# The down projection of a fused attention and FFN kernel: sixteen blocks in three passes, or seven products of half-size blocks

**Trace summary.** One profiled execution on the slowest core, in us unless ns is written; L12 is line 12 of the kernel. 1 busy time (PEld: TensorE's weight loads), 2 busy tenths in 40 slices (PEclk: granted clock), 3 DMA queues, 4 the chain that ended last, 5 costly groups with the idle time before them and its releaser, 6 DMA issues.

```text
span 2037.7 us, 29091 instructions
## 1 busy us (share of the span) xinstructions
PE 1998.2 (98%) x9800; PEld 1677.5 (82%) x9800; DVE 1224.3 (60%) x1818; ACT 913.2 (45%) x2218; POOL 653.4 (32%) x601
## 2 busy tenths in 40 slices
PE   8999999999999999999999999999999999999999
PEld 6888888888888888888888878777888888888877
DVE  7767776776776864545543655574544545444455
ACT  4873683586387443333333434343333333233334
POOL 2440441242244554544542201023454454300000
PEclk9999999999999999999999999999999999999999
DMA  5225215324424222212213576763222222256676
GB/s 199 82 91 191 90 49 210 118 58 161 143 60 173 89 83 93 92 62 93 93 62 127 188 253 189 239 207 104 82 93 75 79 93 79 87 171 207 209 237 220
DMA packets 90634, 266.49 MB, mean 131 GB/s; under 512 B 11184, under 2 KB 37296, under 8 KB 85168
## 3 DMA queue, kind: packets, MB, share of 16 engines
q1 hardware_dynamic: 90256, 264.81, 38.8%
q10 hardware_dynamic: 288, 0.52, 0.1%
HBM read 221.25 MB, written 39.32 MB: 128 GB/s over the span
## 4 chain that ended last, share of the span: by engine, by line
PE 87%; DVE 7%; ACT 4%; issue 1%; DMA 0%; DVEq 0%; SPq 0%; ACTq 0%
PE ps L1507 27%; PE ps L1508 27%; PE ps L1509 27%; ACT pb L787 2%; PE ps L1557 2%; PE ps L1549 1%; PE ps L1548 1%; DVE wc_l L1059 1%; DVE qo_l L1095 1%; DVE qo_h L1095 1%; DVE kb_h L1109 1%; ACT wc_h L730 1%; DVE xo L1405 1%; PE ps L1602 1%; DVE dl L1059 1%
## 5 line engine op out<-in xcount | busy, mean ns | idle before, releaser
L1507 PE MATMUL ps<-xop_h,w_h 128*128 128x512 f32 x1208 | 473.2, 392 | 3.0 <-issue 3.0
L1508 PE MATMUL ps<-xop_l,w_h 128*128 128x512 f32 x1208 | 471.2, 390 | 0.0
L1509 PE MATMUL ps<-xop_h,w_l 128*128 128x512 f32 x1208 | 471.1, 390 | 0.0
L1507 PE MATMUL ps<-dh,hh 128*128 128x512 f32 x672 | 265.1, 394 | 6.3 <-DVE xo L1405 5.1
L1507 PEld LDWEIGHTS ps<-xop_h,w_h 128*128 128x128 f32 x1208 | 227.5, 188 | 50.3 <-issue 3.4
L1509 PEld LDWEIGHTS ps<-xop_h,w_l 128*128 128x128 f32 x1208 | 227.4, 188 | 47.3
L1508 PEld LDWEIGHTS ps<-xop_l,w_h 128*128 128x128 f32 x1208 | 227.5, 188 | 46.6
L1509 PE MATMUL ps<-dh,hl 128*128 128x512 f32 x672 | 261.9, 390 | 0.0
L1508 PE MATMUL ps<-dl,hh 128*128 128x512 f32 x672 | 261.9, 390 | 0.0
L1059 DVE TENSOR_TENSOR w_l<-fraw,w_h 128x512 fp32r<-128x512 f32 x130 | 129.4, 996 | 213.5 <-ACT w_h L730 213.5
L730 ACT ACTIVATE w_h<-fs 128x512 fp32r<-128x512 f32 x168 | 105.7, 632 | 292.5 <-PE ps L1509 281.7
(11 more groups left out here) (161 smaller groups left out, 3856.3 us busy)
## 6 DMA issues: line engine op xcount, KB each, us to landing
dr<-in_wd SPq DMA_DIRECT2D x132, 512.0 KB, 4.3
fraw<-in_wf SPq DMA_DIRECT2D x42, 1024.0 KB, 5.4
wc_raw<-in_wc SPq DMA_DIRECT2D x44, 512.0 KB, 4.3
hd<-hb SPq DMA_DIRECT2D x42, 512.0 KB, 2.9
hr<-hd SPq DMA_DIRECT2D x84, 192.0 KB, 2.9
wr_raw<-in_wr SPq DMA_DIRECT2D x20, 512.0 KB, 3.6
x<-in_x SPq DMA_DIRECT2D x4, 2048.0 KB, 11.4
x1d<-x SPq DMA_DIRECT2D x16, 512.0 KB, 4.8
```

What stands on the lines that cost most here:

```text
L1507: pe.matmul(out, w_hi_, m_h, start=first, stop=False, skip_group_check=goes_on)
L1508: pe.matmul(out, w_hi_, m_l, start=False, stop=False, skip_group_check=goes_on)
L1509: return pe.matmul(out, w_lo_, m_h, start=False, stop=last, skip_group_check=goes_on)
```

**Old kernel.**

| what | value |
|---|---|
| median of three runs | 2035.76 us |
| profiled execution: own time | 2039.46 us |
| its span in the trace | 2037.7 us |
| TensorE busy | 1998.2 us (98%) |
| VectorE, ScalarE, GpSimd busy | 1224.3, 913.2, 653.4 us |
| matmuls of the down steps | 3 x 672 full, 2 x 32 of the last feature tile |
| down steps of the first half | from 1115.7 to 1376.9 us |

**Reference program.**

```python
x = x + jnp.tanh(g_xattn[0]) * _L0_xattn_ref(_layernorm(x), ctx_4096, ctx_4096, Wq, Wk, Wv, Wo)
x = x + jnp.tanh(g_ffn[0]) * _L0_ffn_ref(_layernorm(x), W_gate, W_up, W_down)

def _L0_ffn_ref(x, W_gate, W_up, W_down):      # F = 2752, D = 1024
    xt = x.reshape(-1, x.shape[-1])            # 16 x 128 tokens
    up = xt @ W_up.T
    gate = jax.nn.silu(xt @ W_gate.T)
    return (gate * up @ W_down.T).reshape(x.shape)
```

**Patch.** The down projection of a half, y = h Wd with h as (2 token halves x 2 feature tiles of a pair) and Wd as (2 feature tiles x 2 halves of 512 columns), is computed as seven products for each pair of feature tiles (11 pairs, the second tile of the last one padded by zeros). GpSimd makes five sums of h for each pair beside gate and up, and in the first half five sums of Wd, which are kept in DRAM for both halves. Each product runs over all 11 pairs (77 steps of 12 matmuls), and VectorE adds its four PSUM groups to one or two quarters of y, which lie in SBUF for all 1024 tokens. The ring of split operands stays at three, the raw ones have four buffers; PSUM groups rotate over six banks in the first half and eight in the second. Loops of the down steps are written out.

```diff
+PAIRS_B = FT // 2
+C11, C12, C21, C22 = range(4)
+H_SUMS = 5
+H_A11, H_A22 = 5, 6
+W_B11, W_B22 = 5, 6
+DOWN = ((0, 0, ((C11, 1), (C22, 1))),
+        (2, W_B11, ((C21, 1), (C22, -1))),
+        (H_A11, 1, ((C12, 1), (C22, 1))),
+        (4, 3, ((C22, 1),)),
+        (H_A22, 2, ((C11, 1), (C21, 1))),
+        (1, W_B22, ((C11, -1), (C12, 1))),
+        (3, 4, ((C11, 1),)))
+ND = len(DOWN)
+STEPS_B = ND * PAIRS_B
 RING = 3
+RAWS = 4
+BANKS = ((0, 1, 2, 4, 3, 5), (0, 1, 2, 4, 3, 5, 6, 7))
+PAIR_IN = {1: 0, 2: 1, 4: 2, 5: 3}
...
+            def load_down(s, n):                       # SyncE
+                m, q = n // PAIRS_B, n % PAIRS_B
+                k = n % RAWS
+                hx, wx, _ = DOWN[m]
+                if n >= RAWS:
+                    sp.wait_ge(b_lo, step(s, n - RAWS))
...
+                sp.dma_start(raw[k][:, 0, :], hs[s][q][hx]).then_inc(raw_in[k], 16)
+                sp.dma_start(raw[k][:, 1, :], w).then_inc(raw_in[k], 16)
...
+                for n in range(7, STEPS_B):
+                    load_down(s, n)
+                    if n == PAIRS_B:
+                        load_xo(s, C11)
+                        load_xo(s, C22)
...
+            def even_sum(s, c, i):                     # GpSimd
...
+                nc.gpsimd.tensor_tensor(hsum[:, 4, :], hb[0][:, 1, :], hb[0][:, 0, :], ALU.subtract).then_inc(hs_ready, 1)
+            def pair_of_h(s, c, i):
...
+                nc.gpsimd.tensor_tensor(hsum[:, 0, :], a11, a22, ALU.add).then_inc(hs_ready, 1)
+                nc.gpsimd.tensor_tensor(hsum[:, 1, :], a11, a12, ALU.add).then_inc(hs_ready, 1)
+                nc.gpsimd.tensor_tensor(hsum[:, 2, :], a21, a22, ALU.add).then_inc(hs_ready, 1)
+                nc.gpsimd.tensor_tensor(hsum[:, 3, :], a12, a22, ALU.subtract).then_inc(hs_ready, 1)
+            def down_weight_sums(q, i):
...
+                nc.gpsimd.tensor_tensor(wsum[:, 0, :], b11, b22, ALU.add).then_inc(ws_ready, 1)
...
                 with pool.Fori(0, TRIPS) as i:
-                    for c in (1, 2):
-                        hidden(s, c, i)
-                        weight_sums(s, c + 2, i)
+                    hidden(s, 1, i)
+                    weight_sums(s, 3, i)
+                    pair_of_h(s, 1, i)
+                    hidden(s, 2, i)
+                    weight_sums(s, 4, i)
+                    even_sum(s, 2, i)
+                    if s == 0:
+                        down_weight_sums(1, i)
...
-                elif j == 1:                           # ScalarE, weight_hi of the second half's first quad
-                    act.wait_ge(b_lo, 2 * STEPS_B * s)
-                elif j in (2, 3):
-                    act.wait_ge(xp_done, 28 * s + 28)
-                elif j > 3:
-                    act.wait_ge(f_done, QUADS * PASSES * s)
+                elif j in (0, 3):
+                    act.wait_ge(stored[C12 if j else C21], 16 * stores(C12 if j else C21) * s)
+                elif j in (1, 2, 4):
+                    act.wait_ge(*stepped(s - 1, STEPS_B - (2 if j == 1 else 1)))
+                else:
+                    act.wait_ge(*stepped(s - 1, STEPS_B - 3))
...
+            def down_hi(s, n):
+                if n >= RING:
+                    act.wait_ge(*stepped(s, n - RING))
...
+                act.wait_ge(raw_in[n % RAWS], arrived(s, n))
+                copy(bh[n % RING][:, :, :], raw[n % RAWS][:, :, :]).then_inc(b_hi, 1)
...
+            def down_lo(s, n):                         # VectorE
...
+                minus(bl[n % RING][:, :, :], raw[n % RAWS][:, :, :], bh[n % RING][:, :, :]).then_inc(b_lo, 1)
+            def add_down(s, m, k):
+                dve.wait_ge(y_done, y_count(s, m, k + 1))
+                for c, sign in DOWN[m][2]:
+                    dve.wait_ge(xo_in[c], 16 * len(xo[c]) * (s + 1))
+                    gate = tg[:, 1:2] if sign > 0 else tgn[:, :]
+                    ins = nc.vector.scalar_tensor_tensor(quarter(c, k), ps[:, BANKS[s][(4 * m + k) % len(BANKS[s])], :],
+                                                         gate, quarter(c, k), ALU.mult, ALU.add)
+                ins.then_inc(y_free, 1)
...
+                for n in range(STEPS_B):
+                    m, f = n // PAIRS_B, n % PAIRS_B
+                    ends = f == PAIRS_B - 1 and m < ND - 1
+                    if ends:
+                        add_down(s, m, 0)
+                    if RING <= n + 2 < STEPS_B:
+                        down_lo(s, n + 2)
+                    if ends:
+                        add_down(s, m, 1)
+                    elif m > 0 and f < 2:
+                        add_down(s, m - 1, 2 + f)
+                    if more and m in PAIR_IN and 0 <= f - 3 < PROD:
+                        pair_tokens_lo(s + 1, PAIR_IN[m], f - 3)
+                    if more and n in NORM_IN:
+                        normalise2(s + 1, *NORM_IN[n])
...
+            def down_step(s, n):                       # TensorE
+                m, f = n // PAIRS_B, n % PAIRS_B
+                hi, lo = bh[n % RING], bl[n % RING]
+                banks = BANKS[s]
+                pe.wait_ge(b_lo, step(s, n))
+                for k in range(4):
+                    g = 4 * m + k
+                    if f == 0:
+                        if g >= len(banks):
+                            pe.wait_ge(y_free, Y_ALL * s + g - len(banks) + 1)
...
+                    toks = slice(k * P, (k + 1) * P)
+                    ins = three(ps[:, banks[g % len(banks)], :], hi[:, 0, toks], lo[:, 0, toks], hi[:, 1, :], lo[:, 1, :],
+                                f == 0, f == PAIRS_B - 1)
...
+                    if k == 1 and s + 1 < NS and m in PAIR_IN and 0 <= f - 3 < PROD:
+                        pair_tokens(s + 1, PAIR_IN[m], f - 3)
```

More of the change, by code:

```diff
@@ L156, in gated_cross_attention_ffn @@
         tg = small("tg", [P, 2])
+        tgn = small("tgn", [P, 1])
         o_xop = (86016, 186368, 0, 16384, 32768, 49152, 65536)
@@ L171, in gated_cross_attention_ffn @@
         gg = at("gg", [P, TOK], F32, o_gg)
-        hb = at("hb", [P, 2, TOK], F32, o_hb)
+        hb = [at(f"hb{n}", [P, 2, TOK], F32, o) for n, o in enumerate((o_hb, 145408))]
+        hsum = at("hsum", [P, H_SUMS, TOK], F32, 149504)
+        wsum = at("wsum", [P, 3, HALF], F32, 159744)
+        dw = at("dw", [P, 2, D], F32, 178176)
         cc = at("cc", [P, 2, TOK], F32, o_cc)
@@ L270, in gated_cross_attention_ffn @@
         h_ready = sem("h_ready")
[L271 to L274, removed]
+        ha_out, hb_out, hs_out = sem("ha_out"), sem("hb_out"), sem("hs_out")
+        hs_ready = sem("hs_ready")
+        hb_zero = sem("hb_zero")
+        dw_in = sem("dw_in")
+        ws_ready, ws_out = sem("ws_ready"), sem("ws_out")
+        raw_in = [sem(f"raw_in{n}") for n in range(RAWS)]
         b_hi, b_lo = sem("b_hi"), sem("b_lo")
@@ L278, in gated_cross_attention_ffn @@
         y_free = sem("y_free")
-        xo_in = sem("xo_in")
-        stored = sem("stored")
+        xo_in = [sem(f"xo_in{c}") for c in range(4)]
+        stored = [sem(f"stored{c}") for c in range(4)]
         def column_slot(i):
@@ L318, in raw_arrived, with pairs, summed, step @@
             return i * 16 + 16 * (FT // 2 * s + c // 2 + 1)
[L321 to L328, removed]
+        def pairs(s, c, i):
+            return i + (PAIRS_B * s + c // 2)
+        def summed(s, c, i, n):
+            return i * H_SUMS + (H_SUMS * (PAIRS_B * s + c // 2) + n + 1)
+        def step(s, n):
+            return STEPS_B * s + n + 1
+        def arrived(s, n):
+            return 32 * (s * len(range(n % RAWS, STEPS_B, RAWS)) + n // RAWS + 1)
+        def stepped(s, n):
+            m, f = n // PAIRS_B, n % PAIRS_B
+            if f == PAIRS_B - 1:
+                return y_done, Y_ALL * s + 4 * (m + 1)
+            return f_done, ND * (PAIRS_B - 1) * s + (PAIRS_B - 1) * m + f + 1
+        def y_count(s, m, k):
+            return Y_ALL * s + 4 * m + k
+        def stores(c):
+            return 4 if c == C11 else len(xo[c])
         block = ctx.enter_context(nc.Block())
@@ L435, in load_fraw @@
                 elif c == 1:
-                    sp.wait_ge(y_done, y_count(s, 0, 0))
+                    sp.wait_ge(b_lo, step(s - 1, STEPS_B - 2))
                 elif c > 1:
@@ L455, in store_h, with store_odd @@
+            def store_odd(s, c, i):
+                sp.wait_ge(h_ready, twos(s, c, i, 1))
                 if c == QUADS:
-                    sp.dma_start(hd[s][c, 0:FR, :], hb[0:FR, :, :].rearrange("p a n -> p (a n)")).then_inc(h_out, 16)
-                else:
[L458 to L480, removed]
-                else:
[L482 to L485, removed]
@@ L498, in gate_up @@
[L498 to L507, removed]
+                    load_fraw(s, 3, i)
+                    if s == 0:
+                        store_ws(0, i)
@@ new lines, in gate_up @@
+                    store_odd(s, 1, i)
+                    load_fraw(s, 4, i)
+                    store_sums(s, 1, i)
+                    if s == 0:
```

(229 more changed lines are left out.)

243 lines of the change are left out of this document (124 added, 119 removed).

**Forecast.** The prediction took TensorE to bound both changed stages: 2035.8 us, less 52.7 for fewer matmuls, less 13 for old waits, plus 6 for new waits, gave 1976 us, with 1965 to 1997 as the range.

**After the run.** Run time went down by 2.4%.

The changed kernel took 1987.99 us (median of four runs, 1986.94 to 1988.57) against 2036.8 us before: a ratio of 0.9758, 95% interval 0.9746 to 0.9769, or 48.8 us less. That lies inside the predicted range, 12 us above the predicted value.

What follows compares the result with a forecast made beforehand.

Steps and rivals of the forecast that it cites:

- the count of matmuls: Down steps of both halves: 232 matmuls fewer in each half's 1040 to 924 taken together, at 0.227 us, 52.7 us less.
- The pitch of a matmul: TensorE in both changed stages: a matmul costs 0.227 us from start to start, not its listed 0.39.
- The old waits: TensorE's waits for drained banks, split tokens and between the halves: 13 of 16 us should go.
- transposed tokens: TensorE's 4.9 us wait for the next half's split tokens should go, being spread one to a step.
- the passage between the halves: Between halves: 2.99 us idle and about 3 us of slow matmuls, most of these 6 us expected back.
- GpSimd's added work: First half's gate and up: 22 operations per pair of quads take 32.8 us, fitting within TensorE's 38.1 us.
- The strongest way to slower: First half: GpSimd operations stretch to 2.0 us beside busier VectorE, 62 us or more lost, ending about 2041 us.
- the term for new waits: Down steps: bank drains at product ends plus y load and contention, about 6 us added.
- the load of y at step 11 with contention: Down steps: the 2 MB of y loaded at step 11 and contention may cost 3 us more.
- the forecast gain: Whole kernel: time was to fall from 2035.8 us to 1976 us; chance 0.94 of faster by over 0.2%.

**Why the prediction was right in direction and 12 us too fast.**

The main cause of the gain is the count of matmuls. TensorE is full in the down stages, and 232 matmuls fewer at 0.227 us from start to start are 52.7 us; the two traces lie 53.0 us apart (2037.7 and 1984.7 us of span) and the medians 48.8 us. With 234 matmuls put back the kernel took 2026.4 us instead of 1988.0, 38.4 us more. In its trace 10.3 us of idle time and 2.8 us of slow starts went at the same time, since longer steps let late operands catch up; with these counted, the 234 matmuls took 52.3 us of TensorE's time. That kernel, with two matmuls more than the one before the change, was still 11.9 us faster than it: so much the new arrangement is worth where its own new waits are mostly hidden. In the changed kernel they are not, and they cost about as much as the old ones.

Step by step:

- **The pitch of a matmul, 0.227 us and not the listed 0.39 us, was right.** By the listed length 232 matmuls would have been 90 us. The Trainium skill, in "TensorE: Matmul & The Clock Gate", section "Back-to-back issue gap", gives the gap of an isolated matmul at the full clock as the columns over the clock plus 2.5 ns, 215.8 ns for 512 columns, and about 131 ns in a sustained stream of weight loads and matmuls. This case's fp32r matmuls, each with its own weight load, lie 226.8 ns apart (4.99 us for 22), so here the trace decides.
- **The old waits went, as forecast, and more fully.** The prediction had 13 us of 16 us go: 5.1 for drained banks, 4.9 for transposed tokens, and 6 at the passage between the halves. The wait for transposed tokens is gone; their transposed blocks now lie 12 matmuls apart, where most lay only 3 apart. At the passage the 2.99 us idle and the slow matmuls behind them are gone (the next half's gate and up took 410.7 us instead of 413.7). Of the waits for drained banks three of 0.62 us are left, which the prediction counted among the new ones.
- **GpSimd's added work costs nothing beside gate and up, as forecast.** It was busy 325 of 380 us in the first half's gate and up, up from 181 of 390, and the stage took 421.3 us in both kernels. The strongest way to slower, operations of 2.0 us on average, did not come about: 220 operations in 325 us are 1.48 us each. Its last sums do cost time, behind the end of the stage, as the next point says.
- **The step that failed is the term for new waits, about 6 us.** I had put it on drained banks (half a microsecond at five ends; the trace shows 0.62 us at three) and on the load of y at step 11 with contention (3 us; the trace shows a wait of 2.6 us, whose end is set by the weights of step 12, issued behind y and 9.65 us on their way). What I had not looked for is the order of the one DMA queue at the start of a down stage. The store of the last pair's sums is issued only when GpSimd has made them, 13 us into the stage, and in the same queue behind it stand the raw operands of step 7 (a step is 12 matmuls, counted from 0) and, in the first half, 2 MB of tokens that VectorE must normalise ahead of the low part of step 6. TensorE stood 7.0 us there in the first half and 3.4 us in the second, 10.4 us that the prediction did not have, and lost more at a granted clock of 0.50 behind each. With both groups of loads issued ahead of that store, and nothing else changed, the kernel took 1976.9 us; with the tokens alone moved 1982.6 us, with the raw operands alone 1981.4 us.
- Net, the idle time did not fall (14.2 us before, 14.8 after), and with the slow starts TensorE lost 23.2 us before and 24.7 after, 1.5 us more where the prediction had 7 us less. An end of the kernel 1.2 us shorter, which was in no term, makes up for a little. That leaves the traces' gain of 53.0 us about 7 of the 11 us below the forecast gain of 59.8; the other 4 us are the distance between this pair of traced runs and the medians (48.8 us).

Why GpSimd was so late with four small sums: they can only start at 1120.7 us, 5 us into the stage, behind a product whose input ScalarE finishes at 1118.1, and the four take 7.9 us. At the 1.29 us that such a sum takes undisturbed they would be 5.2 us, so by this estimate about 3 us of the 13 are contention. Beside VectorE's 128x1024 subtractions they took up to 2.27 us, and those subtractions up to 2.3 us instead of 1.2. The Trainium skill ("SBUF — State Buffer", section "Who interferes with whom") says that a VectorE instruction with both inputs in SBUF contends with a GpSimd instruction that reads SBUF, and one with at most one input there, outside the two-port modes, does not. The traces agree: beside gate and up the subtraction of the split weights, both inputs in SBUF, went from 823 to 1029 ns on average as GpSimd's work grew, and VectorE's operations there with one of two inputs in PSUM stayed at 0.69 us.

**What to carry to other kernels.**

Where TensorE is full, price a change in the number of matmuls by the distance between their starts, and then look at the stage's edges rather than at its middle: in program order behind one late store, every later load is late. Follow each queue and each in-order engine through the first ten steps of a new stage, and ask what stands behind the item that is ready last. And when work is put back to measure its price, read the idle time in the trace beside the total, as the added work may hide waits that were there.

**What the runs showed of the hardware that was not expected.**

- An idle stretch can cost more than its length. After 7.0 us idle the next 11 matmuls start 0.43 us apart or a little more instead of 0.227, at a granted clock of 0.50, the lower level of 1.2 GHz against 2.4 GHz. After 3.4 us and after 2.6 us idle, about 8 do so, after the 2.6 us with a delay of 1.3 us, and after 0.6 us none: the granted clock stays at 1.00. In the changed kernel 5.5 us were lost at half the clock, beside 14.8 us of idle time.
- Behind each of the 28 blocks of four 128x128 transposes the second of the next full matmuls starts 0.31 us after the first instead of 0.227, at the full clock. With the like behind short waits that is 3.3 us in the changed kernel, and 3.1 us in the one before.
- The DMA engines ran at 350 GB/s, busy 97%, from 1129 to 1142 us, while the stored sums, the tokens and the raw operands stood in the queue together. The raw loads of 256 KB, 2.8 and 3.1 us to land by the median of the whole kernel, took 7.7 and 7.9 us there.
